# A decoder layer: scores in four 32-row tiles, x transposed by the host, latents evacuated by VectorE, and a new order of the attention

### Which function is being tuned?

```python
x = layernorm(x)
cq = layernorm(x @ W_dq, q_ln_w, q_ln_b)        # 256 -> 128
ckv = layernorm(x @ W_dkv, kv_ln_w, kv_ln_b)    # 256 -> 170
Q, Qr = cq @ W_uq, rope(cq @ W_qr)              # 14 heads and 2 rotary heads
KV = ckv @ W_ukv                                # keys of 14 heads, values of 16
Kr = rope(x @ W_kr)
scores = einsum('bhqd,bhkd->bhqk', q, k) / sqrt(16)
attn = softmax(where(causal, scores, -inf))
out = einsum('bhqk,bhkd->bhqd', attn, V) @ W_o.T
```

### What was edited?

The host's preparation of `x` now also gives `x_t`, x transposed. For tiles 2 to 7 the kernel projects this x, not normalized, with weights from which the mean over their rows has been taken (`weight_mean`, `centre_weights`), and the scale that the normalization would have given goes into the variances of the latents and into the rotary keys. The scores of a tile are computed in eight matmuls of 32 rows and 256 columns, four row groups into four banks; the heads are reordered for it in the weights. The latents of tiles 2 to 7 are evacuated by VectorE and not by ScalarE. The lists of TensorE, ScalarE and VectorE have a new order, in which the second half of the context's keys and values has moved into the first two tiles. In the cross attention VectorE adds the residual, which a matmul with the identity had added, and ScalarE's evacuation there goes. Two of eight expert weight loads are issued later, since `x_t` lies in their place at first. The loops over the expert blocks are unrolled.

```diff
-        kbd = sb("kbd", [128, 2, 2, CH, T])
+        kbd = sb("kbd", [128, 2, 2, 2, T])
-        score_bank = lambda n: bank[(0, 1, 7)[n % 3]]
+        score_bank = lambda n: bank[(7, 0, 1, 5)[n % NC]]
+        qk_bank = lambda b: bank[3 if b else 5]
...
+            sp.dma_start(xTr, x_t[:, :, 2:, :]).then_inc(ld_x_t, 16)
...
             def front_project(b):
-                pe.wait_ge(act_x_T, b + 1)
+                if b < 2:
+                    pe.wait_ge(act_x_T, b + 1)
+                if b == 2:
+                    pe.wait_ge(ld_x_t, 16)
+                    pe.wait_ge(dve_centred, 1)
...
+            def weight_mean():
+                pe.wait_ge(set_mean, 1)
+                for k in range(KD):
+                    last = mm(bank[2][:, 0:MW], mean_w[:], wm_s[:, k, :], start=k == 0, stop=k == KD - 1)
+                last.then_inc(pe_w_mean, 1)
...
             def keys_values(b):
-                pe.wait_ge(act_latents, b + 1)
+                pe.wait_ge(act_latents, b + 1) if b < 2 else pe.wait_ge(dve_latents, b - 1)
...
-            def score_pair(m):
...
+            def mask(b, r):
+                if b:
+                    pe.wait_ge(act_exp, NC * (b - 1) + r + 1)
+                mm(score_bank(r)[:].rearrange("p (h k) -> p h k", h=CH), idb, maskb.unsqueeze(1).to_broadcast([128, CH, T]),
+                   start=True, stop=False, skip_group_check=True)
+
+            def scores(b):
+
                 pe.wait_ge(dve_qk_T, b + 1)
...
+                for g in range(2):
+                    for r in range(NC):
+                        rows = slice(32 * r, 32 * r + 32)
+                        last = mm(score_bank(r)[:, g * 2 * T:(g + 1) * 2 * T].rearrange("p (h k) -> p h k", h=2),
+                                  qkT[rows, b % 2, g, :], kbd[rows, b % 2, g, :, :], start=False, stop=g == 1,
+                                  skip_group_check=True)
+                last.then_inc(pe_scores, 1)
...
             def out_project(b):
                 pe.wait_ge(dve_attn_normed, b + 1)
-                pe.wait_ge(act_keys_values, min(b + 3, B))
+                pe.wait_ge(dve_qk_T, min(b + 3, B))
...
-            def cross_residual(q):
...
# TensorE's list
+            for i in range(B):
+                n = NC * i
+                mask(i, 3)
+                scores(i)
+                if tiles(i - 1):
+                    prob_transpose(n - 1)
+                    weigh_values(n - 2)
+                if i == 0:
+                    ctx_keys(1, 0)
+                if i == 1:
+                    ctx_values(1, 1)
+                if tiles(i - 2):
+                    cross_transpose(i - 2)
+                if tiles(i - 1):
                     weigh_values(n - 1)
+                    rden_transpose(i - 1)
                 if tiles(i + 2):
                     front_project(i + 2)
...
+                prob_transpose(n)
+                if i == 0:
+                    ctx_keys(1, 1)
+                if tiles(i + 1):
+                    qk_transpose(i + 1)
+                prob_transpose(n + 1)
+                weigh_values(n)
+                if i == 0:
+                    ctx_values(1, 0)
...
                 if tiles(i - 1):
+                    out_project(i - 1)
+                prob_transpose(n + 2)
+                weigh_values(n + 1)
                 if tiles(i + 2):
                     latent_transpose(i + 2)
                 if tiles(i + 1):
+                    mask(i + 1, 0)
+                    mask(i + 1, 1)
+                if tiles(i + 2):
+                    keys_values(i + 2)
...
+                if tiles(i + 1):
+                    mask(i + 1, 2)
...
# VectorE
+            def latents_out(b):
+                dve.wait_ge(pe_latents_T, b + 1)
+                dve.wait_ge(pe_queries, b - 1)
+                V.tensor_scalar(cqT[:, b % 2, :], latent_bank(b)[:, 0:T], lnq_s[:, 0:1], lnq_s[:, 1:2], ALU.mult, ALU.add)
+                for k in range(2):
+                    last = V.tensor_scalar(ckvT[:, b % 2, k, :], latent_bank(b)[0:KPH, (k + 1) * T:(k + 2) * T],
+                                           lnkv_s[:, k, 0:1], lnkv_s[:, k, 1:2], ALU.mult, ALU.add)
+                last.then_inc(dve_latents, 1)
+
+            def centre_weights():
+                dve.wait_ge(pe_w_mean, 1)
+                V.tensor_tensor(wm_s[:], wm_s[:], bank[2][:, 0:MW].unsqueeze(1).to_broadcast([128, KD, MW]),
+                                ALU.subtract).then_inc(dve_centred, 1)
...
             for i in range(B):
+                if tiles(i - 1):
+                    denominators(i - 1)
                 if tiles(i + 1):
                     q_out(i + 1)
-                row_max(NC * i)
-                row_max(NC * i + 1)
-                if tiles(i - 1):
-                    denominators(i - 1)
+                for r in range(NC):
+                    row_max(NC * i + r)
...
                 if tiles(i + 2):
                     latent_variance(i + 2)
-                if tiles(i + 3):
-                    x_normalize(i + 3)
+                if tiles(i - 1):
+                    out_normalize(i - 1)
+                if tiles(i + 1):
+                    qk_out(i + 1)
                 if tiles(i + 2):
                     latent_normalize(i + 2)
                 if tiles(i - 1):
-                    out_normalize(i - 1)
-                row_max(NC * i + 2)
-                row_max(NC * i + 3)
-                if tiles(i + 1):
-                    qk_out(i + 1)
-                if tiles(i - 1):
                     residual_attention(i - 1)
-                if tiles(i + 4):
-                    x_variance(i + 4)
+                if tiles(i + 3):
+                    x_variance(i + 3)
                 if tiles(i - 1):
                     x1_normalize(i - 1)
+                if tiles(i + 2):
+                    latents_out(i + 2)
...
             def ffn_variance(q):
-                dve.wait_ge(act_x2, q + 1)
+                dve.wait_ge(pe_cross_out, q + 1)
+                V.tensor_tensor(x_s[:, 2 * q:2 * q + 2, :].rearrange("p b d -> p (b d)"), bank[cross_bank[q % 2]][:],
+                                x1_s[:, 2 * q:2 * q + 2, :].rearrange("p b d -> p (b d)"), ALU.add).then_inc(dve_x2, 1)
...
-            with pe.Fori(0, FULL) as nth:
+            for nth in range(FULL):
```

More of the change, by code:

```diff
@@ L327, in _, with expert_weights @@
             sp.dma_start(sgu_s[:], s_gu_d.rearrange("(k p) n -> p k n", p=128)).then_inc(ld_shared, 16)
[L328 to L331, removed]
+            def expert_weights(k, e):
+                sp.dma_start(gu_s[:, k, e:e + 4, :],
+                             w_gu[e:e + 4, k * 128:(k + 1) * 128, :].rearrange("e p n -> p e n")).then_inc(ld_gate_up, 16)
+            for k, e in ((0, 0), (0, 4), (0, 8), (0, 12), (1, 0), (1, 4)):
+                expert_weights(k, e)
             for k in range(2):
@@ L462, in front_project @@
                 for k in range(KD):
-                    last = mm(latent_bank(b)[:, 0:MW], xT[:, b % 2, k, :], wm_s[:, k, :], start=k == 0, stop=k == KD - 1)
+                    last = mm(latent_bank(b)[:, 0:MW], xT[:, b, k, :] if b < 2 else xTr[:, k, b - 2, :], wm_s[:, k, :],
+                              start=k == 0, stop=k == KD - 1)
                 last.then_inc(pe_latents, 1)
+            def weight_mean():
[3 more added lines that the diff above has]
+                last.then_inc(pe_w_mean, 1)
             def latent_transpose(b):
@@ L474, in keys_values @@
             def keys_values(b):
-                pe.wait_ge(act_latents, b + 1)
+                pe.wait_ge(act_latents, b + 1) if b < 2 else pe.wait_ge(dve_latents, b - 1)
+                if b == 1:
+                    pe.wait_ge(act_keys_values, 1)
+                if b == 2:
+                    pe.wait_ge(act_ctx_values, 3)
                 if b >= 3:
@@ L485, in qk_transpose @@
                 pe.wait_ge(act_keys_values, b + 1)
-                pe.wait_ge(act_x_T, min(b + 2, B))
+                if b == 2:
+                    pe.wait_ge(act_ctx_values, 4)
+                if b >= 3:
+                    pe.wait_ge(act_x1_T, b - 2)
                 for k in range(4):
-                    last = tr(bank[5][:, k * T:(k + 1) * T], qk[:, b % 2, k * 128:(k + 1) * 128], idf)
+                    last = tr(qk_bank(b)[:, k * T:(k + 1) * T], qk[:, b % 2, k * 128:(k + 1) * 128], idf)
                 last.then_inc(pe_qk_T, 1)
-            def score_pair(m):
[L493 to L499, removed]
-                pe.wait_ge(dve_qk_T, b + 1)
[L501 to L504, removed]
+            def mask(b, r):
+                if b:
+                    pe.wait_ge(act_exp, NC * (b - 1) + r + 1)
+                mm(score_bank(r)[:].rearrange("p (h k) -> p h k", h=CH), idb, maskb.unsqueeze(1).to_broadcast([128, CH, T]),
+                   start=True, stop=False, skip_group_check=True)
+            def scores(b):
+                pe.wait_ge(dve_qk_T, b + 1)
+                for g in range(2):
```

(155 more changed lines are left out.)

102 lines of the change are left out of this document (44 added, 58 removed).

### What did one profiled run look like?

How to read it: one execution, slowest core, us unless ns; L and a number is a source line. 1 busy time by engine, 2 the same in 40 slices (tenths; PEclk the granted TensorE clock), 3 DMA queues, 4 the chain that set the end, 5 groups by cost and what they waited for, 6 DMA issues and landing times.

```text
span 305.3 us, 5043 instructions
## 1 busy us (share of the span) xinstructions
PE 267.3 (88%) x1480; PEld 175.1 (57%) x1481; DVE 158.6 (52%) x466; ACT 133.1 (44%) x472; POOL 95.6 (31%) x114
## 2 busy tenths in 40 slices
PE   2998699898989898799898999988999999999952
PEld 1564243444444444466776686755777777777641
DVE  2652725666666565454368638863433333334346
ACT  2244745767676766778305464211222222222110
POOL 3200101111111010010116410247677777775500
PEclk9999969999999999999999999999999999999985
DMA  7999975000000020000000220004233333332166
GB/s 218 278 325 368 284 181 145 6 0 0 3 1 2 0 80 0 2 0 3 1 2 0 70 71 0 0 4 109 79 103 103 103 103 103 103 103 85 70 189 226
DMA packets 20157, 26.89 MB, mean 88 GB/s; under 512 B 2656, under 2 KB 17386, under 8 KB 20138
## 3 DMA queue, kind: packets, MB, share of 16 engines
q1 hardware_dynamic: 15115, 16.98, 18.8%
q0 software_dynamic: 2976, 8.13, 9.0%
q10 hardware_dynamic: 2047, 1.54, 1.6%
HBM read 20.48 MB, written 6.16 MB: 87 GB/s over the span
## 4 chain that ended last, share of the span: by engine, by line
PE 66%; ACT 14%; DVE 6%; issue 5%; DMA 5%; POOL 2%; SPq 1%; DVEq 0%; POOLq 0%; ACTq 0%
PE bank L822 12%; ACT pr_s L943 10%; PE bank L829 8%; PE bank L511 7%; PE bank L479 5%; PE bank L504 3%; PE bank L523 3%; PE bank L814 2%; PE bank L600 2%; PE bank L806 2%; DMA gu_s<-expert_out 2%; PE bank L463 2%; PE bank L748 2%; ACT prT L933 1%; PE bank L481 1%
## 5 line engine op out<-in xcount | busy, mean ns | idle before, releaser
L933 ACT ACTIVATE prT<-bank 128x512 f32<-128x512 f32 (+1 forms) x63 | 30.9, 491 | 73.9 <-PE bank L814 54.9
L943 ACT ACTIVATE pr_s<-bank,mx 128x128 f32<-128x128 f32 x128 | 44.8, 374 | 1.7 <-DVE mx L1182 1.7
L822 PE MATMUL bank<-gu_s,bxT 128*128 x124 | 41.9, 461 | 0.0
L1466 DVE COPY by<-bank 128x256 f32<-128x256 f32 x31 | 13.2, 425 | 42.8 <-PE bank L829 42.8
L442 POOL DMA_INDIRECT expert_out<-by,prT x31 | 30.6, 986 | 15.1 <-DVE by L1466 7.8
L511 PE MATMUL bank<-tab,pr_s 128*128 128x128 f32 x128 | 20.8, 285 | 15.3 <-ACT pr_s L943 14.5
L437 POOL DMA_INDIRECT qx_s<-ffn_in,prT x31 | 30.2, 973 | 12.7 <-issue 7.3
L361 POOL TENSOR_TENSOR rs<-ve,halfpow 128x1 f32<-128x1 f32 x16 | 9.2, 574 | 75.2 <-DVE ve L1163 75.2
L511 PEld LDWEIGHTS bank<-tab,pr_s 128*128 128x128 f32 x128 | 13.7, 141 | 32.8 <-ACT pr_s L943 26.1
L829 PE MATMUL bank<-dn_s,prT 88*128 x124 | 31.8, 380 | 0.0
L1182 DVE TENSOR_REDUCE mx<-bank 128x4 f32<-128x512 f32 x32 | 20.6, 684 | 14.2 <-PE bank L504 14.2
(11 more groups left out here) (172 smaller groups left out, 468.3 us busy)
## 6 DMA issues: line engine op xcount, KB each, us to landing
gu_s<-in_w_gu SPq DMA_DIRECT2D x8, 704.0 KB, 9.8
dn_s<-in_w_dn SPq DMA_DIRECT2D x4, 704.0 KB
qx_s<-in_ctx_in SPq DMA_DIRECT2D x2, 512.0 KB, 9.6
ffn_in<-x_s SPq DMA_DIRECT2D x4, 256.0 KB, 2.1
cv_s<-expert_out SPq DMA_DIRECT2D x4, 256.0 KB, 3.5
gu_s<-expert_out SPq DMA_DIRECT2D x4, 256.0 KB, 5.6
out<-x_s ACTq DMA_DIRECT2D x8, 128.0 KB, 2.6
sgu_s<-in_s_gu_d SPq DMA_DIRECT2D x1, 704.0 KB, 7.7
```

The source lines that it names most:

```text
L822: last = mm(bank[2 + par][:, 0:2 * I], bxT[:, par, k, :], gu_s[:, k, bass.ds(e, 1), :], start=k == 0, stop=k == KD - 1)
L933: copy = lambda o, i: nc.scalar.activation(o, i, ACT.Copy)
L943: last = nc.scalar.activation(pr_s[:, n % 2, h, :], score_bank(n)[:, h * T:(h + 1) * T], ACT.Exp, bias=mx[:, n % 4, h:h + 1], accum_out=de ...
```

### How long did it take before?

| | |
|---|---|
| time, median of 3 runs | 306.7 us |
| profiled execution, its own time | 307.17 us |
| its span in the profile | 305.3 us |
| TensorE busy | 267.3 us (88%), 1480 matmuls |
| VectorE busy | 158.6 us (52%) |
| ScalarE busy | 133.1 us (44%) |
| GpSimd busy | 95.6 us (31%) |
| granted TensorE clock, mean | 0.974 of full speed |

### Did it help?

The kernel now needs 1.0% more time.

The changed kernel takes 309.5 us, the median of 17 runs (306.64 to 312.7); the kernel before took 306.65 us in as many runs beside it. The ratio is 1.0105, with a 95% interval of 1.0072 to 1.0139: slower by 1%.

The account below looks back on a forecast made before the run. The prediction took a ring of waits through in-order queues to set the attention tile, with no engine full. Gains of 2 + 4 + 2 + 2 + 0.5, about 10.5 us, gave 296 us, between 286 and 304.

Parts of the forecast that it names:

- the sum: Whole kernel: gains of 2 + 4 + 2 + 2 + 0.5, about 10.5 us, giving 296 us.
- The 2 us forecast for six steady tiles: Attention loop: a ring of about 14.7 us a tile, against 15.05 us before, gives only 2 us over six tiles.
- The 2 us for the half-clock stretch: First attention tile: more work for TensorE may shrink the half-clock stretch, where 1.81 us became 3.37, by 2 us.
- The ring of a tile: Attention tile: waits from VectorE's evacuated latents through TensorE's work and back through VectorE's list, about 14.7 us.
- The steady tiles at full clock throughout: Six steady attention tiles: about 14.7 us each, 2 us gained together, with no half-clock loss in the sum.
- its sentence on the other side: Attention: ring of 15.7 us and another half-clock stretch of 4 us leave only the last tiles' gains, about 309 us.
- a ring of 15.7 us: Attention, unfavourable case: the ring through VectorE takes 0.65 us more for each of six tiles.
- The last two tiles: End of the attention loop: with no latents to prepare, these tiles should give 2 us each.
- The context's keys and values: Ahead of the loop: items of 1.73 and 2.04 us go into the first tiles, against the weights' mean: 2 us net.
- After the attention: After the loop: residual products go, VectorE gets the additions, about 0.5 us gained; unrolling the expert loop gives nothing.
- The 32-row scores: Attention on TensorE: eight 256-column tiles, four side by side, halve 18.7 us over eight tiles, about 1.15 us a tile.

Follow-up runs that it names:

- the four experiments: The changed kernel with, separately: four mask matmuls repeated (305.0 us); latents' evacuation moved up VectorE's list (299.95 us); latents evacuated by ScalarE (300.1 us); projection of x doubled (317.75 us).
- the latents first: The changed kernel with the latents' evacuation moved up VectorE's list, right behind the attention's residual: 299.95 us, ratio 0.987 to the kernel before.
- the latents by ScalarE: The changed kernel with the latents of tiles 2 to 7 evacuated by ScalarE again, at the end of its list: 300.1 us, ratio 0.987 to the kernel before.

### Why was the prediction wrong?

The prediction said 296 us, 286 to 304; the kernel took 309.5 us, slower where faster was forecast. The main cause: in the new order TensorE waits 1.69 us in every steady tile of the attention for latents that VectorE evacuates as the last long item of its list; behind this wait the granted clock fell to half in three of four steady tiles, which then took 16.2 us where a tile at full clock took 14.5 and the kernel before 15.05. With this wait partly filled by four repeated matmuls, and nothing else changed, every steady tile of the profile took 14.5 us and the kernel 305.0; with the latents moved two items up in VectorE's list the wait was 0.7 us, no steady tile lost the clock, and the kernel took 299.95 us. The clock turned a gain into a loss, but it is not the whole miss: the 305.0 us with this wait filled are still above the range, since other gains of the sum did not come either.

The spans of the two profiles, 305.3 and 307.4 us, split up at the same points of the work (the keys and values of a tile are those that the trace shows first in TensorE's list for it):

| stretch | before | after | difference | forecast |
|---|---|---|---|---|
| start to keys and values of tile 2 | 39.83 us | 40.16 us | +0.33 | -2 |
| from there to those of tile 3 | 18.35 | 18.48 | +0.13 | -2.3 |
| four steady tiles, to those of tile 7 | 60.15 | 63.05 | +2.90 | -1.3 |
| last two tiles, to the first matmul of the cross attention's mix | 37.40 | 38.07 | +0.67 | -4.3 |
| the rest | 149.57 | 147.64 | -1.93 | -0.5 |

(The 2 us forecast for six steady tiles are spread at 0.33 us each: one tile in the second line, four in the third, one in the fourth. The 2 us for the half-clock stretch stand in the second line.)

- The ring of a tile (latents by VectorE, then keys, values, queries, masks and scores on TensorE, then the row maxima and the rest of VectorE's list, up to the next latents), put at 14.7 us: right. It has 14.52 us at full clock, made up as forecast: 2.4 us for keys, values and queries, 1.5 for masks and scores, 2.5 for the row maxima, 0.8 of waiting for the projection of x, and 7.3 for the rest of the list. And moving the latents two items up in VectorE's list brought it to 13.55 us where 13.6 was expected.
- The steady tiles at full clock throughout: the step that failed. The prediction's sum left the half clock to the first tile and gave it no price in the six steady ones; a further stretch of it stood only in its sentence on the other side, which came out at 309 us. But that sentence also wanted a ring of 15.7 us, which did not come, and the gain of the last two tiles, which did not come either; so that it met the measured time is luck. The clock alone cost 1.65 us in each of three tiles, 5 us. The warning lay in the prediction's own numbers: with 1.15 us of scores less in a tile that shrinks by 0.35 us, TensorE's idle time had to grow from 1.8 us a tile to about 2.6. It came to 2.7 us, of which 1.69 stand in one place, in front of keys and values, and 1.03 in a wait for ScalarE. The Trainium skill, "TensorE: Matmul & The Clock Gate", section "HAM oscillation — how this bites in real kernels", describes this failure: a wait that comes back in every round of a loop can bring the half clock in every round. The traces agree in that, with 3 of 4 steady tiles in the changed kernel and 3 of 4 where the projection of x was computed twice and the wait was 1.72 us. They differ in the size: the section's waits, for transfers, are of about 3 to 5 us, and here they are of 1.69 us.
- The half-clock stretch of the first tile, forecast to shrink by 2 us: it stayed, with 6.8 us at half clock in both profiles. Keys and values took 3.57 us there, where the kernel before had 3.37. With four repeated masks in front of keys and values the half clock lasted 3.4 us, and the keys and values of tile 3 started at 56.72 us and not at 58.64; so most of these 1.9 us lay in the clock.
- The context's keys and values moved from ahead of the loop into its first tiles, forecast to give 2 us net: nothing is left. The first scores start at 24.38 us, 4.2 us earlier than before, but the keys and values of tile 2 start 0.33 us later. The chain of the first tile runs through the moved work, on TensorE and on ScalarE (two evacuations of 0.60 us, each in front of exponentials). This is read from the trace; no run undid it.
- The last two tiles, forecast to give 2 us each: they gave nothing. TensorE waits there for ScalarE's evacuation of the probabilities (1.43 us at 129.3 to 130.75 us, and 2.22 us up to 145.4), where the longest wait of the kernel before was 1.36 us; and the clock is at half from about 131.3 to 134.7 us, which costs about 1.7 us, where the kernel before kept the full clock. In all kernels with the new order, whether the latents were moved, the wait was filled or the projection was doubled, the last two tiles took 38.0 to 38.1 us with 3.4 us of half clock among them, so none of those edits touches what sets them. The reason is read from the trace and was not taken apart by a run.
- After the attention, forecast at -0.5 us: -1.9 us between these two profiles. The cross attention and the router, up to the expert loop, gave 0.8 us at full clock in both, the unrolled expert loop took 73.5 us in both, and 1.1 us came behind it, where the mean clock was 0.79 before and 0.87 after. In the profiles of the four experiments, which have the same code behind the attention, the part took 148.9 to 149.5 us, and each of them has a stretch of 3.4 us at half clock in the cross attention, which neither of the two profiles has. So the forecast is about right, and how much of it is seen hangs on the clock.
- The 32-row scores do what was forecast: 1.08 us for a tile at full clock, where two pairs of the old form took 2.1. Records of keys and values, with 480 columns, take 0.47 us each one after the other; by this pace sixteen records of 256 columns would take about 4.0 us (an estimate), and they took 1.08, four at a time. That fits what the Trainium skill says in "TensorEngine Tiling (Array Packing)", section "Key Properties": different tiles can run matmuls in parallel. The saving was real, and most of it turned into waiting.

Against the forecast of 10.5 us less, the span is 12.6 us too long, in three parts of about one size: 4.8 us up to the keys and values of tile 3, 4.2 in the four steady tiles (5 us of half clock, less what the ring gave beyond its forecast), and 5.0 in the last two; the rest gave 1.4 us more than forecast. Only the part of the steady tiles was taken apart by runs; the causes of the other two stay open.

### What carries over to other kernels?

Where work is taken from the busiest engine but the ring through the others keeps its length, the saved time comes back as waiting, and on TensorE a wait that repeats in one place can cost the clock for the work behind it, more than the saving. So look, after a new order, for the one longest wait of TensorE in a round, and for the item at the end of another engine's list that ends it: moving this item up by two places was worth 9.6 us here, where the order before the move made the kernel 2.9 us slower. To find out whether a loss is the clock or the wait itself, fill part of the wait with harmless matmuls: the item that ends the wait stays where it is, and only the clock changes; here the tiles came to just the length of the one full-clock tile.

### What was not expected of the hardware?

- The clock can fall late. In the windows around the wait that ended at 74.85 us it was 1.00 throughout, and it fell about 1.8 us after TensorE had gone back to work; around the wait that ended at 58.64 us, about 0.9 us after. (Not always: in the last tile of the kernel with the wait filled it fell 0.2 us before the end of a wait of 2.22 us for ScalarE.) A glance at the clock during a wait does not show what the wait will cost.
- The same wait does not always bring the fall: of five waits of 1.68 to 1.69 us in one profile, those that ended at 91.01 and 121.69 us were followed by the full clock. The 17 runs of the changed kernel spread over 306.6 to 312.7 us, and the mean clock of its executions over 0.943 to 0.958. The wait of 1.43 us in the last two tiles was followed by the half clock in this profile, and by the full clock in that of the kernel with the filled wait. Waits of 0.70 to 0.87 us in front of the steady tiles brought it in none of twelve (four tiles each in the kernels with the wait filled, the latents first, and the latents by ScalarE). In the kernel before, a wait of 1.3 us for the exponentials in each steady tile brought it in none of four.
- ScalarE's records grow while its pace does not. From 65.3 to 72.3 us of the changed kernel the records of the exponentials lengthen from 0.36 to 0.50 us, while each starts 0.34 to 0.35 us after the one before within a group of four, as in the kernel before. The group's mean between 50 and 125 us, 433 ns against 373, says that ScalarE has become slower, and it has not.

```profile
65.32 0.36 ACT L968 ACTIVATE pr_s<-bank,mx 128x128 f32<-128x128 f32 x1
...
65.66 0.37 ACT L968 ACTIVATE pr_s<-bank,mx 128x128 f32<-128x128 f32 x1
...
71.59 0.50 ACT L968 ACTIVATE pr_s<-bank,mx 128x128 f32<-128x128 f32 x1
...
71.93 0.50 ACT L968 ACTIVATE pr_s<-bank,mx 128x128 f32<-128x128 f32 x1
```
